# Expert tiles: turns of x and h moved from TensorE to VectorE, down two tiles behind

### Which function is being tuned?

```python
def _L0_ffn_ref(x, gate_w, gate_up_proj, down_proj):       # E = 8 experts, H = D = 512
    hidden = x.reshape(-1, H)
    routing_weights = jax.nn.softmax(hidden @ gate_w.T, axis=-1)
    topk_weights, topk_indices = jax.lax.top_k(routing_weights, 2)
    ...
    gate_up = jnp.einsum('th,ehq->teq', hidden, gate_up_proj)
    gate, up = jnp.split(gate_up, 2, axis=-1)
    expert_outputs = jnp.einsum('teq,eqh->teh', jax.nn.silu(gate) * up, down_proj)
    out = jnp.sum(expert_outputs * routed[:, :, None], axis=1)
```

### What does the change do?

x is loaded as four quarters in 512 B pieces, so that one VectorE transpose in 32x32 blocks leaves its transpose in PSUM. The gated h is stored to a DRAM buffer and read back in the same layout, then turned by VectorE too. Only the last tile's h is still turned by TensorE. The weights' rows are loaded in the order that fits (partition p holds rows 4p to 4p+3). TensorE's order in a body becomes gate(t), down(t-2), up(t). The number of tiles of an expert is at least one.

```diff
@@ -1882,6 +1882,7 @@
             then(dve.tensor_tensor(more[:], cnt[:, :, None].to_broadcast([P, E, TILES]),
                                    step_no[:, None, :].to_broadcast([P, E, TILES]), ALU.is_gt))
             then(dve.tensor_reduce(nt[:], more[:], axis=AX.X, op=ALU.add))
+            then(dve.tensor_scalar(nt[:], nt[:], 1.0, None, ALU.max))
...
-        eng.dma_start(self.low[:, s, part].bitcast(F32), self.sources[part][e].rearrange("(c p) f -> p c f", p=P)
+        eng.dma_start(self.low[:, s, part].bitcast(F32), self.sources[part][e].rearrange("(p c) f -> p c f", p=P)
...
-        xt = [sb(f"f_xt{s}", [P, D]) for s in range(2)]
+        xz = [sb(f"f_xz{s}", [P, QUADS, P]) for s in range(2)]
+        hz = sb("f_hz", [P, QUADS, P])
+        h_rows = nc.dram_tensor("h_rows", (QUADS, P, P), F32, kind="Internal").ap()
...
             def load(t, s):
                 r = entry(sp, rt.row_i, t, 0, last_row)
-                sp.dma_start(xt[s][:], rt.x_rows[bass.ds(r, P), :]).then_inc(x_in[s], 16)
+                for q in range(QUADS):
+                    part = rt.x_rows[bass.ds(r, P), q * P:(q + 1) * P].rearrange("(a j) e -> j a e", a=QUADS)
+                    sp.dma_start(xz[s][q * Q:(q + 1) * Q], part).then_inc(x_in[s], 16)
 
             def store(t, s):
                 rows = bass.ds(t * P if isinstance(t, int) else sp.snap(t * P), P)
                 sp.wait_ge(y_ready, t + 1)
                 sp.dma_start(rt.y_rows[rows, :], yt[s][:]).then_inc(y_out[s], 16)
 
+            def store_h(t):
+
+                sp.wait_ge(h_ready, t + 1)
+                if later(t, 1):
+                    sp.wait_ge(h_full, t)
+                sp.dma_start(h_rows.rearrange("q p e -> p q e"), h[:].rearrange("p (q e) -> p q e", q=QUADS)).then_inc(h_out, 16)
+
+            def load_h(t):
+                sp.wait_ge(h_out, 16 * (t + 1))
+                sp.dma_start(hz[:], h_rows.rearrange("q (j a) e -> (q j) a e", a=QUADS)).then_inc(h_in, 16)
+
             def body(t, s, more):
+                if later(t, 1):
+                    store_h(t - 1)
                 if more:
                     sp.wait_ge(x_full, t + 1)
                     load(t + 2, s)
                 if later(t, 1):
-                    store(t - 1, 1 - s)
+                    load_h(t - 1)
+                if later(t, 2):
+                    store(t - 2, s)
...
-            def turn_x(t, s, n):
-                pe.wait_ge(x_in[s], 16 * n)
-                if later(t, 1):
-                    pe.wait_ge(xL_ready, t)
+            def turn_last():
+
+                pe.wait_ge(h_ready, TILES)
+                pe.wait_ge(hL_ready, TILES - 1)
                 for c in range(C):
-                    last = pe.transpose(TX[:, c * P:(c + 1) * P], xt[s][:, c * P:(c + 1) * P], ident[:])
-                last.then_inc(x_full, 1)
-
-            def turn_h(t):
-                pe.wait_ge(h_ready, t + 1)
-                if later(t, 1):
-                    pe.wait_ge(hL_ready, t)
-                for c in range(C):
-                    last = pe.transpose(TH[:, c * P:(c + 1) * P], h[:, c * P:(c + 1) * P], ident[:])
+                    last = pe.transpose(TH[:, c * P:(c + 1) * P], h[:].rearrange("p (m c) -> p c m", c=C)[:, c, :], ident[:])
                 last.then_inc(h_full, 1)
...
-            def body(t, s, n):
+            def body(t, s):
                 slot = entry(pe, rt.slot_i, t, 0, SLOTS - 1)
                 parts = entry(pe, rt.part_i, t, 0, PARTS * (E - 1))
                 pe.wait_ge(xL_ready, t + 1)
@@ -2161,26 +2177,24 @@
                 if later(t, 1):
                     pe.wait_ge(sg_ready, t)
                 product(G, xH[s], xL[s], slot, GATE).then_inc(g_full, 1)
+                if later(t, 2):
+                    down(t - 2)
                 if later(t, 1):
-                    turn_h(t - 1)
-                if not later(t, 1):
-                    turn_x(t + 1, 1 - s, n)
+                    pe.wait_ge(h_ready, t)
                 pe.wait_ge(w_parts, pe.snap(parts + UP + 1))
                 product(U, xH[s], xL[s], slot, UP).then_inc(u_full, 1)
-                if later(t, 1) and n is not None:
-                    turn_x(t + 1, 1 - s, n)
-                if later(t, 1):
-                    down(t - 1)
...
+            body(0, 0)
+            body(1, 1)
+            body(2, 0)
+            with pe.Fori(1, TILES // 2 - 1) as i:
+                body(2 * i + 1, 1)
+                body(2 * i + 2, 0)
+            body(TILES - 2, 1)
+            body(TILES - 1, 0)
+            down(TILES - 2)
+            turn_last()
             down(TILES - 1)
...
             def body(t, s, more):
+                if more:
+                    take_x(t + 1, 1 - s)
                 act.wait_ge(g_full, t + 1)
                 act.wait_ge(h_ready, t)
                 act.activation(sg[:], G[:], ACT.Silu).then_inc(sg_ready, 1)
                 if later(t, 1):
                     take_h(t - 1)
-                if more:
-                    take_x(t + 1, 1 - s)
-
 
             take_x(0, 0)
...
+            def turn_x(t, s, loads):
+
+                dve.wait_ge(x_in[s], 16 * QUADS * loads)
+                dve.transpose(TX[:].rearrange("p (c a j) -> p a c j", c=C, a=QUADS),
+                              xz[s][:].rearrange("p a (r c) -> p a c r", c=C)).then_inc(x_full, 1)
+
+            def turn_h(t):
+
+                dve.wait_ge(h_in, 16 * (t + 1))
+                dve.transpose(TH[:].rearrange("p (c j a) -> p a c j", c=C, a=QUADS),
+                              hz[:].rearrange("p a (r c) -> p a c r", c=C)).then_inc(h_full, 1)
...
-                    dve.wait_ge(h_full, t)
+                    dve.wait_ge(h_out, 16 * t)
                 dve.tensor_tensor(h[:], U[:], sg[:], ALU.mult).then_inc(h_ready, 1)
...
-            def body(t, s, stored, more):
+            def body(t, s, stored, loads):
+                if later(t, 1):
+                    gate(t - 1)
+                if not later(t, 2) and later(t, 1):
+                    token_weights()
+                if loads is not None:
+                    turn_x(t + 1, 1 - s, loads)
+                    low_x(t + 1, 1 - s)
+                if not later(t, 1):
+                    token_places()
+                if later(t, 1):
+                    turn_h(t - 1)
+                if later(t, 2):
+                    take_y(t - 2, s, stored)
                 if later(t, 1):
                     low_h(t - 1)
-                else:
-                    low_x(t + 1, 1 - s)
-                    token_places()
-                gate(t)
-                if not later(t, 1):
-                    token_weights()
-                if later(t, 1) and more:
-                    low_x(t + 1, 1 - s)
-                if later(t, 1):
-                    take_y(t - 1, 1 - s, stored)
 
             def token_places():
```

More of the change, by code:

```diff
@@ L2000, in experts @@
         h_full, hH_ready, hL_ready, y_ready = sem("f_h_full"), sem("f_hH_ready"), sem("f_hL_ready"), sem("f_y_ready")
+        h_out, h_in = sem("f_h_out"), sem("f_h_in")
         count_step, w_step, counts_made, weights_made = sem("c_count_step"), sem("c_w_step"), sem("c_counts_made"), sem("c_weights_made")
@@ L2042, in _ @@
             body(0, 0, True)
-            with sp.Fori(0, TILES // 2 - 1) as i:
+            body(1, 1, True)
+            body(2, 0, True)
+            with sp.Fori(1, TILES // 2 - 1) as i:
                 body(2 * i + 1, 1, True)
@@ L2047, in _ @@
             body(TILES - 1, 0, False)
+            store(TILES - 2, 1)
             store(TILES - 1, 0)
@@ L2204, in body @@
                     take_h(t - 1)
-                if more:
-                    take_x(t + 1, 1 - s)
             take_x(0, 0)
             body(0, 0, True)
-            with act.Fori(0, TILES // 2 - 1) as i:
+            body(1, 1, True)
+            body(2, 0, True)
+            with act.Fori(1, TILES // 2 - 1) as i:
                 body(2 * i + 1, 1, True)
@@ L2332, in _ @@
             low_first(0, GATE)
+            turn_x(0, 0, 1)
             low_first(0, UP)
@@ L2337, in _ @@
             rank_weights()
[L2338 to L2342, removed]
-            with dve.Fori(2, TILES // 2 - 1) as i:
[L2344 to L2347, removed]
+            body(0, 0, None, 1)
+            body(1, 1, None, 2)
+            body(2, 0, 0, 2)
+            body(3, 1, 0, 3)
+            body(4, 0, 1, 3)
+            with dve.Fori(2, TILES // 2 - 1) as i:
+                body(2 * i + 1, 1, i - 1, i + 2)
+                body(2 * i + 2, 0, i, i + 2)
+            body(TILES - 2, 1, TILES // 2 - 2, TILES // 2 + 1)
+            body(TILES - 1, 0, TILES // 2 - 1, None)
+            gate(TILES - 1)
+            take_y(TILES - 2, 1, TILES // 2 - 1)
             low_h(TILES - 1)
```

### What does the profiler show before the change?

How to read it: one execution, slowest core, us unless ns; L and a number is a source line. 1 busy time by engine, 2 the same in 40 slices (tenths; PEclk the granted TensorE clock), 3 DMA queues, 4 the chain that set the end, 5 groups by cost and what they waited for, 6 DMA issues and landing times. The chain is left out here.

```text
span 1291.8 us, 29814 instructions
## 1 busy us (share of the span) xinstructions
PE 1199.7 (93%) x10484; PEld 737.6 (57%) x10485; DVE 724.5 (56%) x1508; ACT 451.4 (35%) x1006; POOL 592.5 (46%) x641
## 2 busy tenths in 40 slices
PE   2899999999999999999989699996799999999993
PEld 1344444444444444444457477774688888888882
DVE  5555567655557755556379768887532232323235
ACT  3443445443445543445146234443112121111110
POOL 1113333223333222333059578886396665521972
PEclk9999999999999999999999799997899999999997
DMA  9645665455676555667365567642124344412556
GB/s 332 242 165 185 229 236 204 159 186 169 224 236 218 165 181 168 210 221 225 118 222 147 172 168 242 203 136 107 50 81 166 118 154 155 153 58 75 156 159 187
DMA packets 110308, 225.50 MB, mean 175 GB/s; under 512 B 10104, under 2 KB 46584, under 8 KB 106144
## 3 DMA queue, kind: packets, MB, share of 16 engines
q1 hardware_dynamic: 94032, 181.32, 42.2%
q0 software_dynamic: 10288, 33.57, 7.7%
q10 hardware_dynamic: 5920, 9.72, 2.4%
HBM read 178.95 MB, written 45.61 MB: 174 GB/s over the span
## 5 line engine op out<-in xcount | busy, mean ns | idle before, releaser
L340 POOL TENSOR_TENSOR wb<-wb,w 128x512 f32<-128x512 f32 x120 | 149.4, 1278 | 328.5 <-ACT wb L526 328.5
L410 PE MATMUL S<-ctxT,x 32*64 32x416 f32 (+1 forms) x4096 | 185.4, 511 | 13.3 <-DVE ctxT L666 13.3
L410 PEld LDWEIGHTS S<-ctxT,x 32*64 32x64 f32 x4096 | 108.9, 133 | 91.1 <-issue 44.0
L648 DVE STREAM_TRANSPOSE ctxT<-ctx_one 128x1024 f32<-128x1024 f32 (+1 forms) x128 | 115.0, 947 | 23.4 <-DMA ctx_one<-in_ctx_dram 23.3
L445 PE MATMUL O<-ctx_one,probsT 128*64 128x512 f32 (+1 forms) x448 | 110.4, 608 | 0.0
L540 ACT ACTIVATE x<-S,w2R,w3R 128x128 f32<-128x128 f32 x256 | 93.6, 492 | 19.2 <-PE S L401 19.2
L2059 POOL TENSOR_TENSOR w_low<-w_low,w_high 128x2048 fp32r<-128x2048 f32 x21 | 96.8, 4611 | 1.7
L2237 DVE TENSOR_TENSOR f_hL<-f_TH,f_hH 128x512 fp32r<-128x512 f32 x39 | 27.0, 692 | 116.8 <-ACT f_hH L2197 116.8
L2202 ACT ACTIVATE sg<-f_G 128x512 f32<-128x512 f32 x39 | 23.3, 598 | 194.3 <-PE f_G L2144 194.3
L526 ACT ACTIVATE wb<-w,hcb 128x512 f32<-128x512 f32 x120 | 77.6, 746 | 0.0
L1522 PE MATMUL Pb<-w_high 128*32 128x128 f32 x2016 | 69.8, 280 | 6.4 <-DVE w_high L1813 6.3
(11 more groups left out here) (294 smaller groups left out, 2582.5 us busy)
## 6 DMA issues: line engine op xcount, KB each, us to landing
ctx_one<-in_ctx_dram SPq DMA_DIRECT2D x64, 512.0 KB, 4.6
x<-in_ctx_dram SPq DMA_DIRECT2D x16, 1536.0 KB, 9.5
ctx_two<-in_ctx_dram SPq DMA_DIRECT2D x16, 1536.0 KB
ctx_one<-in_ctx_dram SPq DMA_DIRECT2D x64, 256.0 KB, 5.3
w_low<-_L_ffn_gate_up_proj_dram POOLq DMA_DIRECT2D x10, 1024.0 KB, 7.8
f_xt<-routed_x SPq DMA_DIRECT2D x39, 256.0 KB, 2.7
routed_y<-f_yt SPq DMA_DIRECT2D x39, 256.0 KB, 2.0
routed_y<-zero SPq DMA_DIRECT2D x24, 256.0 KB, 10.4
```

What stands on the lines that cost most here:

```text
L340: pool.tensor_tensor(wb[:, slot, b], wb[:, slot, b], w0[:, c], ALU.add).then_inc(wb_ready, 1)
L410: last = pe.matmul(S[64 * b:64 * b + 64, a, 0:tiles * Q], qr[a * Q:(a + 1) * Q, k, 64 * b:64 * b + 64], ctxT[a * Q:(a + 1) * Q, 0:tiles, b ...
L648: return dve.transpose(ctxT[:, pos:pos + n, b], src[:, i:i + n, :].rearrange("p t (k r) -> p t k r", r=Q))
```

### How fast was the old version?

| | |
|---|---|
| median of 3 runs | 1295.41 us (1295.37 to 1298.61) |
| span of the profiled execution | 1291.8 us |
| the timed executions, the profiled one's own time not told apart | 1298.61, 1295.37, 1295.41 us |
| TensorE matmul busy, whole span | 1199.7 us (93%) |
| VectorE busy | 724.5 us (56%) |
| ScalarE busy | 451.4 us (35%) |
| GpSimd busy | 592.5 us (46%) |
| first expert product starts | 913.02 us |
| store of the 34th tile issued | 1232.36 us |

### What was expected?

TensorE was taken as the bound before, at 9.13 us a tile; an 8.65 us ring would save 16 us, 13 after the lag, less 9 for weight loads: about 4 less, 1291 us. Forecast 1290 us, range 1269 to 1318.

### Did it help?

Change in run time: +3.2%.

The changed kernel takes 1338.93 us (median of 4 runs, 1331.89 to 1342.61), the kernel before 1296.12 us (1295.37 to 1298.61): ratio 1.0325, 95% interval 1.0306 to 1.0344. It is 42.8 us slower. The spans of the two profiled executions, 1334.2 and 1291.8 us, differ by 42.4 us, so the traces show the loss.

What follows compares the result with a forecast made beforehand.

Steps and rivals of the forecast that it cites:

- The sum: Whole kernel: 13 us less after down's lag, some 9 us more for weight loads, about 4 us less in all, 1291 us.
- the weight loads: Five expert loads of 3 MB each: 1.5 to 2 us more per load, some 9 us in all.
- the plain rounds: Expert tiles: 8.65 us a tile against 9.13, over 34 tiles 16 us less, 13 after down's lag.
- What TensorE was to gain: Expert tiles: two turns of 0.44 us removed, 9.13 to 8.25 us a tile; best case 27 us less.
- The ring: VectorE gates the next tile only after the last h's DRAM trip and low half: 8.4 us, taken as 8.65.
- The turn: VectorE's turn of h after its load from DRAM: about 0.65 us, estimated from passes of the same size.
- The four loads of x: Transfers of 512 B pieces issued between h's store and h's load: may add 0.2 to 0.4 us a round.
- The store: Gated h written to DRAM in each round: 2.5 us.
- the load: Gated h read back from DRAM in each round: 2.8 us.
- The 0.17 us for the start of the store: Between the gate and h's store in each round: an estimate of 0.17 us.
- down's lag: Down lags two tiles, so one product more, 2.75 us, stands before the store that precedes GpSimd's gathers.
- The other side: Expert tiles: weight loads delay both h transfers by 5 us in all, round 8.9 us, 1315 us; chance of slower 0.39.

### Why was the prediction wrong?

It forecast about 5 us less, 1290 us, within 1269 to 1318. Measured were 1338.93, outside the range and on the other side.

**The main cause.** The gated h now goes to DRAM and back before it can be turned, and VectorE gates the next tile only after the last one's low half is made. This makes a ring of dependences that is one tile long: store, load, turn, copy, low half, gate. Its plain round takes 8.99 us, which eats nearly the whole gain of TensorE's turns (before: 9.13 us a tile; TensorE alone needs 8.16), and when an expert's weights load it takes 13.8. A kernel with the same work and traffic, in which the load that is turned read a fixed block and didn't wait for h's store, took 1270.95 us, 68 less than the changed kernel.

**Which steps failed.** The sum said 4 us less, the two traces differ by 42.4 us more. Of these 46 us, the weight loads (put at 9 us, measured 24.2) make 15, the plain rounds (put at 16 us less, measured 4.5 less over the 33 rounds) 11.5, and some 20 are terms that the sum had at nothing or too low. The first alone would have turned the gain into a loss; no one of them explains the whole.

**What TensorE was to gain: held.** The prediction read two turns of 0.44 us in a tile of 9.13, so 8.25 us of products, and 27 us less in the best case, about 1268 us. With h's load freed from its store, 1270.95 was measured, at 8.16 us a tile. Turning only x on VectorE brought 8.64 us a tile and 1282.16 us in all.

**The ring: seen, but mis-sized.** The prediction named it and put a round at 8.65 us; 8.99 was measured. Two terms were off. The turn was estimated at 0.65 us from other passes of the same size, and it takes 1.10. The four loads of x, issued between h's store and h's load, were given 0.2 to 0.4 us. They cost 1.0: with h's load issued ahead of them, and nothing else changed, the round fell to 8.0 us and the kernel from 1338.93 to 1318.41. In the round shown SyncE waits for nothing between the two: the store's issue takes 0.38 us, looking up x's row and the register work 0.86, the four issues of x 1.87. So h's load goes out 3.25 us after the gate's end (956.05 against 952.80), although the store would land after 2.3. The store was taken at 2.5 us and took 2.3, the load at 2.8 and took 2.6; these two were right to 0.2, read as they were from transfers of the same size in another stage. The 0.17 us for the start of the store are in no run: with h's load issued first, the store begins 0.02 us after the gate.

**The weight loads: the largest step that failed.** "I give each weight load 1.5 to 2 us, some 9 us in all." Measured 24.2 us: in each of the five rounds the store of h lands after 7.6 to 8.7 us, not 2.3, and the round is 4.8 us longer than a plain one. Leaving out these weight loads alone gave 1315.42 us, 23.5 less. The row for x's load of 256 KB had shown how far one transfer can stretch, 2.7 us at the median and 8.2 at worst. The prediction had it, and averaged it down. In the kernel before such a stretch was hidden, since x was loaded two tiles ahead: its gates stay 9.12 to 9.13 us apart through all five weight loads. The ring has no slack, so it pays the worst case nearly in full each time. The Trainium skill (DMA: Bandwidth & Descriptors, Queues, rings and completion order) says that a DMA engine takes turns between its queue rows packet by packet. The trace agrees in so far as h's small transfer and the weights, from different queues, are in flight together and the small one takes over three times as long; how the engines shared their time no row shows.

**What was not counted.** The prediction allowed 2.75 us for down's lag at the end. The traces show 3 us at the start, where VectorE turns x between its other first passes; 3.5 us because the first tile of the kernel before took only 5.6 us; 4.9 us more than plain rounds in the three beside the gathers; 6.7 us from the last needed gate to the second gathers, since the copy of down's result waits in VectorE's order behind a turn that waits for DRAM; and 5 us because the last adds wait for the spare tiles, which now run slower than the gathers.

**The other side, as forecast.** The text's strongest way to a loss, 1315 us, was this mechanism, with 8.9 us a round and 5 us a weight load. Both sizes came true within 0.2 us, though it was the store alone that was delayed, by 5.3 to 6.4 us, and not both transfers. What was missing to 1338.93 was mainly the start, the quick first tile of the kernel before, the gathers and the end.

Against the kernel before's 9.13 us a tile the two traces give these shares: weight loads 23.5 us, start 3.0, gathers 4.5, the late copy 6.7, the end 5; the 25 plain rounds gain 3.3, and the quicker first tile of the kernel before takes that back. Only for the weight loads, and for the start (924.21 us when x alone is turned on VectorE), does a run of its own stand beside them; the gathers, the late copy and the end are read from the two traces and were not tried.

### What carries over to other kernels?

Before a step is taken off the bounding engine, write down the ring that its replacement closes, from a tile's step back to the same step of the next tile. If the ring is as long as the tile, the gain is gone; break it, or keep DRAM out of it. Here the ring closes through VectorE's order, in which the gate stands behind the last tile's turn and low half; another order, a second buffer or one tile more of lag were not tried. A transfer inside a ring counts with its worst time beside the heaviest traffic of the stage; x's load, two tiles ahead, took up to 8.2 us in the kernel before and moved no gate. The sequencer that issues the ring's transfers must issue them first: here one issue moved ahead of four others was worth 20.5 us. And try the halves of a change by themselves; the half for x was worth 1%.

### What was not expected of the hardware?

VectorE's turn of 128x512 elements takes 1.10 us, while its turn of 128x512 elements in the attention stage of the same kernel takes 0.68. Groups of the kernel after, different shapes kept apart:

```profile
L648 DVE STREAM_TRANSPOSE ctxT<-ctx_one 128x1024 f32<-128x1024 f32 x64 | 75.2, 1214 | 14.6 <-DMA ctx_one<-in_ctx_dram 14.6
...
L2251 DVE STREAM_TRANSPOSE f_TH<-f_hz 128x512 f32<-128x512 f32 x38 | 41.8, 1100 | 176.5 <-DMA f_hz<-h_rows 176.5
...
L648 DVE STREAM_TRANSPOSE ctxT<-ctx_one 128x512 f32<-128x512 f32 x64 | 41.0, 680 | 11.1 <-DMA ctx_one<-in_ctx_dram 10.9
```

For the same number of elements the new turn takes 1.6 times as long. It reads with a stride of four elements and writes PSUM, where the other reads dense rows and writes SBUF; which of the two costs was not tried. The Trainium skill (Vector Engine (DVE) Microarchitecture Reference, The reshape front-end and per-opcode configuration) says of the transpose that it sustains one element per cycle per lane. The two rows of 512 elements can't both be that rate, so an estimate for a turn is to be taken from a row with the same access, not from the element count. The prediction's 0.65 us is close to the dense turn's 0.68 and missed the strided one's 1.10.

The clock follows the waits. From 1050 to 1070 us, with 4.93 us of TensorE waiting in it, the granted clock is 0.87, in the kernel before 1.00; after the wait matmuls start 0.42 us apart, at the level of 1.2 GHz, against 0.23 at 2.4 GHz. TensorE's products are no part of the ring in these rounds of the changed kernel. In the kernel that issues h's load ahead of x's they are: after its three longest waits the chain of waits runs over 35 matmuls of 0.43 us instead of 0.23, an estimate of 7 us. What the lower clock cost was not measured apart.
